# First experts, group 0: one weighing ahead of each gate from the fifth expert on, outputs two experts behind, choice steps spread over the gates

**Profile.** The page is one execution under the profiler, slowest core; times in us unless marked ns, Lnnn a source line. Parts: engine busy times, 40 slices in busy tenths (PEclk is TensorE's granted clock), DMA queues, the critical chain, the costliest instruction groups (busy, mean ns, idle before and its releaser), DMA issues.

```text
span 630.7 us, 10200 instructions
## 1 busy us (share of the span) xinstructions
PE 567.1 (90%) x3448; PEld 290.4 (46%) x3448; DVE 405.7 (64%) x1179; ACT 310.5 (49%) x559; POOL 280.8 (45%) x372
## 2 busy tenths in 40 slices
PE   7888795798999989999999999989899999997883
PEld 6676532673333323333335669633223333477542
DVE  5644689586779966866867854745478343547456
ACT  3325665437344443353355646573455555345574
POOL 6600714152433546698696500552244424325253
PEclk9998897579999989999999998998899999999786
DMA  4720000035335333424320100170532230000001
GB/s 122 136 48 2 2 0 2 0 68 128 78 74 131 67 76 100 101 69 113 87 68 13 23 1 1 39 163 0 117 74 62 71 77 9 1 2 1 2 2 68
DMA packets 33044, 34.61 MB, mean 55 GB/s; under 512 B 11304, under 2 KB 20544, under 8 KB 32928
## 3 DMA queue, kind: packets, MB, share of 16 engines
q1 hardware_dynamic: 32992, 33.95, 24.0%
HBM read 32.50 MB, written 1.44 MB: 54 GB/s over the span
## 4 chain that ended last, share of the span: by engine, by line
PE 47%; DVE 7%; POOL 4%; issue 2%; ACT 2%; DMA 1%; SPq 1%; DVEq 0%; POOLq 0%; ACTq 0%
PE ps L2718 9%; PE ps L2708 8%; PE ps L1995 4%; PE ps L1987 4%; PE ps L2061 4%; PE ps L2839 3%; PE ps L2431 3%; PE ps L3149 2%; POOL out_acc L1584 1%; PE ps L2407 1%; PE ps L2377 1%; PE ps L2421 1%; PE ps L3160 1%; SPq L376 1%; DVE ST L489 1%
## 5 line engine op out<-in xcount | busy, mean ns | idle before, releaser
L1584 POOL TENSOR_TENSOR out_acc<-out_acc,tok_tmp 128x512 f32<-128x512 f32 x88 | 113.3, 1288 | 151.5 <-DVE tok_tmp L2583 80.2
L1914 ACT ACTIVATE act_pair<-ps 128x1024 f32<-128x1024 f32 x64 | 65.5, 1023 | 106.0 <-PE ps L1987 106.0
L1987 PE MATMUL ps<-tokP,w_raw 64*128 64x512 f32 x256 | 69.7, 621 | 1.6 <-DVE XIN L1414 1.3
L1995 PE MATMUL ps<-tokP,w_raw 64*128 64x512 f32 x256 | 64.0, 612 | 1.2 <-DVE hid_four L1805 1.2
L2708 PE MATMUL ps<-tokP,w 64*128 64x512 f32 x256 | 64.1, 616 | 0.8 <-ACT hid_four L2649 0.4
L1811 DVE TENSOR_TENSOR tok_tmp<-ps,disp_all 128x512 f32<-128x512 f32 x60 | 41.1, 688 | 30.3 <-PE ps L2061 23.1
L2649 ACT ACTIVATE hid_four<-ps,b 128x1024 f32<-128x1024 f32 x32 | 34.0, 1111 | 33.7 <-PE ps L2708 31.1
L2583 DVE SCALAR_TENSOR_TENSOR tok_tmp<-ps,b,disp_all 128x512 f32<-128x512 f32 x28 | 21.0, 750 | 44.9 <-PE ps L2718 39.5
L509 POOL TENSOR_TENSOR nmean<-mean2x,neghalf 128x8 f32<-128x8 f32 x21 | 5.1, 245 | 91.7 <-DVE var L496 91.6
L2649 ACT ACTIVATE tok_split<-ps,b 128x1024 f32<-128x1024 f32 x32 | 33.9, 1110 | 23.3 <-PE ps L2708 23.3
L1805 DVE TENSOR_TENSOR tok_split<-act_pair,ps 128x1024 f32<-128x1024 f32 x32 | 38.9, 1214 | 9.8 <-ACT act_pair L1914 4.1
(11 more groups left out here) (462 smaller groups left out, 1058.6 us busy)
## 6 DMA issues: line engine op xcount, KB each, us to landing
disp_all<-disp_dram SPq DMA_DIRECT2D x44, 512.0 KB, 6.5
w_raw<-in_L_ffn_w SPq DMA_DIRECT2D x4, 512.0 KB, 9.1
disp_all<-disp_dram SPq DMA_DIRECT2D x4, 384.0 KB, 6.1
XIN<-in_x SPq DMA_DIRECT2D x4, 256.0 KB, 3.8
w_raw<-in_L_ffn_W SPq DMA_DIRECT2D x2, 512.0 KB, 6.0
out<-XIN SPq DMA_DIRECT2D x4, 256.0 KB, 2.2
fc_raw<-in_L_conv_upfc_w SPq DMA_DIRECT2D x1, 512.0 KB, 4.9
w<-in_L_ffn_w SPq DMA_DIRECT2D x1, 512.0 KB, 9.7
```

The costliest lines, as they stand in the source:

```text
L1584: pool.tensor_tensor(out_acc[i % 2][:, :], out_acc[i % 2][:, :], weighed[p % 2], ALU.add).then_inc(mm["acc"].sem, 1)
L1914: act.activation(act_pair[n % 2][:, :], ps[:, 0:2, :].rearrange("p r s -> p (r s)"), ACT.Silu).then_inc(mm["act"].sem, 1)
L1987: last = pe.matmul(ps[:, r, :], w12_raw[half(r), 0, e, :], tokP[half(r), i * CHUNK:(i + 1) * CHUNK], start=True, stop=True)
L1995: last = pe.matmul(ps[:, h2_bank(n) + r, :], w12_raw[half(r), 1, e, :], tokP[half(r), i * CHUNK:(i + 1) * CHUNK], start=True, stop=True)
```

**Starting point.**

| what | us |
|---|---|
| time, median of 3 runs (lowest, highest) | 632.49 (632.18, 633.23) |
| profiled execution, its own time | 632.51 |
| span of the profile | 630.7 |
| PE busy in the span | 567.1 (90%) |
| DVE, ACT, POOL busy | 405.7, 310.5, 280.8 |
| mean granted clock of PE | 0.939 of full |
| first and last matmul of `first` (L1987) start | 136.30, 333.8 |
| `first` of the fifth expert of group 0 starts | 149.33 |
| start of `first` of the pairs 14 of group 0 and 0 of group 1 | 187.54, 193.04 |
| granted clock 200 to 220 us, 220 to 240 us | 1.00, 0.91 |

**Computes.**

```python
logits = einsum('bsd,de->bse', x, gate_w) + gate_b      # 16 experts
top_probs, top_idx = top_k(softmax(logits), 2)
top_probs = top_probs / sum(top_probs)
dispatch = sum(one_hot(top_idx) * top_probs[..., None])
hidden = silu(einsum('bsd,edh->bseh', x, w1)) * einsum('bsd,edh->bseh', x, w2)
expert_out = einsum('bseh,eho->bseo', hidden, w3)
out = einsum('bseo,bse->bso', expert_out, dispatch)
```

**Patch.** In group 0, DVE weighs one output ahead of each gate from the fifth expert on (before: two at a time ahead of the seventh, eighth and ninth gates), does two choice steps behind each of these gates, and begins choice 2 there. PE makes one output an expert, two experts behind. The norms of ACT, the transposes and the logits of groups 1 to 3 come up to one expert earlier. PE's wait for the first step of choice 2 goes from ahead of `first` of the eleventh expert to ahead of its second `second`. Steps 1 to 4 of choice 2 move from group 1 into group 0, its tanh from the fifth to the third expert of group 1. In groups 1 to 3, the second `chunk_norm` of ACT stands behind the silu of expert 10 instead of expert 11.

```diff
@@ -1787,8 +1787,7 @@
 
             return 6 if n >= E1_PAIRED and n % 2 else 2
 
-        E1_FIRST_OUT = {1: (0,), 2: (1,), 6: (2, 3), 7: (4, 5), 8: (6,), 9: (7,)}
-        E1_FIRST_W = {6: (0, 1), 7: (2, 3), 8: (4, 5), 9: (6,)}
+        E1_FIRST_OUT = {1: 0, 2: 1, 4: 2, 5: 3, 6: 4, 7: 5, 8: 6, 9: 7}
 
         def e1_vector(dve):
 
@@ -1823,15 +1822,15 @@
                 gate(0, 1)
                 e1_bn(dve, 3)
                 for e in range(2, E1_PAIRED):
-                    for x in E1_FIRST_W.get(e, ()):
-                        weigh(0, x)
+                    if e >= 4:
+                        weigh(0, e - 4)
                     gate(0, e)
-                    for step in {5: (0, 1, 2), 6: (3, 4), 7: (5, 6), 8: (7, 8)}.get(e, ()):
-                        choose(dve, ch1, 1, step)
+                    if e >= 4:
+                        for step in (2 * e - 8, 2 * e - 7):
+                            choose(dve, ch1, 1, step)
+                choose(dve, ch1, 2, 0)
+                weigh(0, E1_PAIRED - 4)
                 weigh(0, E1_PAIRED - 3)
-                choose(dve, ch1, 2, 0)
-                for step in (9, 10):
-                    choose(dve, ch1, 1, step)
 
             def paired(i, e, prev):
 
@@ -1840,11 +1839,13 @@
                 gate(i, e)
                 if prev is None:
                     if e == E1_PAIRED:
-                        choose(dve, ch1, 1, 11)
+                        choose(dve, ch1, 1, 12)
                         weigh(i, e - 2)
+                    else:
+                        choose(dve, ch1, 2, 1 if e == 12 else 3)
                 else:
                     if prev == 0:
-                        for step in {0: (1, 2), 2: (5, 6), 8: (9, 10)}.get(e, ()):
+                        for step in {0: (5, 6), 2: (8, 9), 8: (11, 12)}.get(e, ()):
                             choose(dve, ch1, 2, step)
                     for step in {4: (0, 1, 2, 3), 6: (0, 1, 2, 3)}.get(e, ()):
                         chunk_stats(dve, 2 * prev + (e == 6), X, m["d_var"], step)
@@ -1855,15 +1856,16 @@
                 gate(i, e + 1)
                 if prev is None:
                     if e == E1_PAIRED:
-                        for step in (12, 13):
-                            choose(dve, ch1, 1, step)
+                        choose(dve, ch1, 1, 13)
+                    else:
+                        choose(dve, ch1, 2, 2 if e == 12 else 4)
                     for t in {12: (0, 1, 2, 3), 14: (4, 5, 6, 7, 8)}.get(e, ()):
                         dw_place(dve, t)
                 else:
                     for step in {4: (4, 5), 6: (4, 5)}.get(e, ()):
                         chunk_stats(dve, 2 * prev + (e == 6), X, m["d_var"], step)
                     if prev == 0:
-                        for step in {0: (3, 4), 2: (7, 8), 8: (11, 12, 13)}.get(e, ()):
+                        for step in {0: (7,), 2: (10,), 8: (13,)}.get(e, ()):
                             choose(dve, ch1, 2, step)
                     if prev == 0 and e == 10:
                         prep_gates(dve)
@@ -1915,29 +1917,25 @@
                     if prev is None:
                         if e == 1:
                             choice_scalar(act, ch1, 0)
-                            norm(1, low)
                         if e == 2:
                             choice_move(act, ch1, 0, 7)
-                            norm(1, high)
-                        if e in (3, 5, 8):
-                            tokens({3: 1, 5: 2, 8: 3}[e])
-                        if e in (3, 4):
-                            norm(2, low if e == 3 else high)
-                        if e in (6, 7):
-                            norm(3, low if e == 6 else high)
-                        if e == 9:
+                        if e in (3, 5, 7):
+                            tokens((e - 1) // 2)
+                        if e in (0, 1, 2, 3, 4, 6):
+                            norm(*{0: (1, low), 1: (1, high), 2: (2, low), 3: (2, high), 4: (3, low), 6: (3, high)}[e])
+                        if e == 8:
                             choice_scalar(act, ch1, 1)
                         if e == 12:
                             choice_move(act, ch1, 1, 5)
                         if e >= E1 - E2:
                             prep_scalar(act, e - (E1 - E2))
                         continue
-                    if prev == 0 and e == 4:
+                    if prev == 0 and e == 2:
                         choice_scalar(act, ch1, 2)
                     if prev == 0 and e == 10:
                         choice_move(act, ch1, 2, 5)
-                    if e in (9, 11):
-                        chunk_norm(act, 2 * prev + (e == 11), m["d_rstd"], m["d_u"])
+                    if e in (9, 10):
+                        chunk_norm(act, 2 * prev + (e == 10), m["d_rstd"], m["d_u"])
                     if e == 12:
                         d_padded(act, prev)
 
@@ -2007,14 +2005,13 @@
                         pe.wait_ge(*m["x3"](G))
                     if e == 2:
                         choice_transpose(pe, ch1, 0, 7)
-                    if e in (3, 5, 8):
-                        tr({3: 1, 5: 2, 8: 3}[e])
-                    if e in (4, 6, 9):
-                        logits({4: 1, 6: 2, 9: 3}[e])
+                    if e in (3, 5, 7):
+                        tr((e - 1) // 2)
+                    if e in (4, 6, 8):
+                        logits(e // 2 - 1)
                     second(0, e)
-                    for x in E1_FIRST_OUT.get(e, ()):
-                        e1_outp(pe, 0, x)
-                pe.wait_ge(*mm["lg_in"](3))
+                    if e in E1_FIRST_OUT:
+                        e1_outp(pe, 0, E1_FIRST_OUT[e])
 
             def paired(i, e, prev):
 
@@ -2030,6 +2027,8 @@
                     pe.wait_ge(*mm["w"](2 + i * E1 + 10))
                     d_tr(pe, prev)
                 second(i, e)
+                if prev is None and e == E1_PAIRED:
+                    pe.wait_ge(*mm["lg_in"](3))
                 second(i, e + 1)
                 first(i, e + 1)
                 if prev is None and e == E1_PAIRED:
```

**After the run.** New time over old: 1.0051, so slower.

The changed kernel takes 634.95 us (median of 20 runs, 632.83 to 636.91), the kernel before 631.42 (20 runs, 627.50 to 633.39). The ratio is 1.0051, with a 95% interval from 1.0039 to 1.0064: it is slower by half a per cent.

What follows compares the result with a forecast made beforehand. The prediction took PE to set the pace where the change acts. From 632.5 us it took 4.1 (group 0) and 3.0 (group 1), added 4.2 (norm) and 1.6 (clock): 631.2 us, between 628.6 and 634.3.

Steps and rivals of the forecast that it cites:

- The loss by the norm: Groups 2 and 3: second chunk norm, waiting for POOL's scale, delays expert 11's silu; 2.1 us a group lost, 4.2 together.
- The clock behind these waits: Groups 2 and 3: clock falling behind the new waits costs 1.8 us each, chance a bit under one half, 1.6 together.
- The gain in group 1: Wait for choice 2 at 224.84 shrinks by 1.2 us and the clock stays up, 1.8 more; together 3.0 us.
- the 1.8 us counted for the clock: Group 1: a wait for choice 2 half as long should keep the clock up behind it, saving 1.8 us.
- the gain of group 0: Group 0: 3 us from the fifth to eleventh expert plus about 1.1 us at choice 1's transpose, together 4.1 us.
- Its first term: Group 0, fifth to eleventh expert: PE takes 24.2 us for work of 21, so 3 us back are expected.
- The second term: Group 0: choice 1 has one step left behind its last gate, so its transpose waits about 1.1 us less.
- a way to 635.0 us: Strongest way to slower: both new norm waits lower the clock and group 1 keeps its slow stretch, 635.0 us.

**Why the prediction was wrong.**

The main cause of the measured outcome is the place of the second channel norm on ACT. It stands behind the silu of expert 10 instead of expert 11, and there it waits for a scale that POOL makes after seven additions: ACT stood idle for 3.27 us ahead of it in group 2. The silu of expert 11 waits behind it, and with it PE, 2.3 us in each of the last two groups. Behind three of the four such waits in the traces (two in the changed kernel, two with the early norm alone) PE then ran at half clock for some microseconds. With this norm put back alone the kernel took 628.44 us, 0.9956 of the kernel before, instead of 1.0051. The early norm alone in the kernel before took 639.02 us, 1.0126. With the norm left early and the scale made one addition sooner it was 629.34 us, 0.9954. So by the ratios the place of this norm costs 6.0 us (1.0051 less 0.9956), and the rest of the change wins 2.8 (0.9956). The prediction counted 5.8 us for the first and 7.1 us for the second: it was the gains that were too large.

Point by point, in the parts of the prediction:

- The loss by the norm, 2.1 us in each of groups 2 and 3 and none in group 1, was right in place and cause. Measured are 1.9 us a group beside the clock. Group 1 indeed lost nothing: with the early norm alone in the kernel before, the transposes of the normed tokens started at 232.57 us against 232.58.
- The clock behind these waits was given 1.6 us in all, at a bit under one half for each. Of the two waits in the changed trace one was followed by half speed (group 2: 3.55 us lost, 1.9 of them the wait), so that this trace has just the 1.6; with the early norm alone both were. By the ratios the norm costs 6.0 us, 2.2 more than its two waits, so the term was a little low on average, if that remainder is clock.
- The gain in group 1, 3.0 us, came as 2.6: the wait for choice 2 fell from 2.38 to 1.46 us, and the clock that had fallen behind it in the trace before stayed up. But the fall does not come behind this wait each time: it came in the two traces with the old order of group 0 (the kernel before, and that with the early norm alone) and not in a third. There, with the norm put back and choice 2 spread as before, PE waited 2.39 us again and the clock stayed up, and the median was only 0.9 us longer than with the norm put back alone. So the 1.8 us counted for the clock may be there in part only; how often it falls in the kernel before was not measured.
- The step that failed is the gain of group 0, put at 4.1 us, which measured 1.4. Its first term was that PE has 21 us of work in the 24.2 us from the fifth expert to the eleventh, so that 3 us can be won. But the waits in these 24.2 us were only two, 0.81 and 1.30 us, 2.1 in all (the first stands in the row below; the other is ahead of the eleventh expert, at 173.57). In the changed kernel PE runs there without a wait and still needs 22.66 us, so 1.6 us were won. An expert without side work takes 2.93 us, which makes 17.6 for the six, where 18 blocks of 0.94 are 16.9. The transposes and logits, put at 4 us, add 5.1: an expert with transposes takes 3.71 us, one with logits 4.04 to 4.14, and there are two and three of these. The second term, 1.1 us at the transpose of choice 1, was 0.5 us in that wait (1.30 to 0.77), and a new wait of 0.81 us for a weighed output took it back: that pair of experts lost 0.73 us and the next piece won 0.52.

The row of the wait of 0.81 us in the kernel before, and those of the tenth expert, without side work, and of the eleventh in the changed kernel:

```profile
156.60 1.05 PE L1973 MATMUL ps<-gw_both,tokP 128*128 128x32 f32 x8 [0.81 <-DVE XIN L1414]
```

```profile
171.72 1.13 PE L1985 MATMUL ps<-tokP,w_raw 64*128 64x512 f32 x4
...
174.65 1.13 PE L1985 MATMUL ps<-tokP,w_raw 64*128 64x512 f32 x4
```

The new wait of 0.81 us, at 181.04 us ahead of an output block, can be read from the changed trace. The two outputs of experts 8 and 9 are weighed behind the choice step 12, and that step's first operation took 1.29 us where its second took 0.28. These are rows of the timelines of DVE, and then of POOL, in the changed kernel:

```profile
178.68 1.29 DVE L1447 TENSOR_TENSOR XIN<-XIN,r 128x128 f32<-128x128 f32 x1
179.89 0.28 DVE L1448 TENSOR_TENSOR XIN<-XIN,r 128x128 f32<-128x128 f32 x1
180.20 1.29 DVE L1810 TENSOR_TENSOR tok_tmp<-ps,disp_all 128x512 f32<-128x512 f32 x2
...
182.53 1.27 DVE L1453 TENSOR_TENSOR XIN<-XIN 128x128 f32<-128x128 f32 x1
```

```profile
177.11 2.70 POOL L1584 TENSOR_TENSOR out_acc<-out_acc,tok_tmp 128x512 f32<-128x512 f32 x2 [2.39 <-DVE tok_tmp L1810]
180.97 2.68 POOL L1584 TENSOR_TENSOR out_acc<-out_acc,tok_tmp 128x512 f32<-128x512 f32 x2 [1.16 <-DVE tok_tmp L1810]
```

Both long operations end within 0.2 us of the end of POOL's pair of additions, at 179.81 and 183.65. The operations of DVE that read PSUM beside these additions keep their usual length. In the kernel before, the first of the two was long as well, beside a pair of additions, but stood behind the weighing, and the second ran between two additions and took 0.29 us. These are its rows, of DVE and then of POOL:

```profile
180.93 1.06 DVE L1447 TENSOR_TENSOR XIN<-XIN,r 128x128 f32<-128x128 f32 x1
...
182.23 0.29 DVE L1453 TENSOR_TENSOR XIN<-XIN 128x128 f32<-128x128 f32 x1
```

```profile
179.16 2.69 POOL L1584 TENSOR_TENSOR out_acc<-out_acc,tok_tmp 128x512 f32<-128x512 f32 x2 [4.63 <-DVE tok_tmp L1811]
183.20 1.27 POOL L1584 TENSOR_TENSOR out_acc<-out_acc,tok_tmp 128x512 f32<-128x512 f32 x1 [1.35 <-DVE tok_tmp L1811]
```

The Trainium skill, page "SBUF — State Buffer", section "Who interferes with whom", says that a DVE instruction with two inputs in SBUF contends with a GpSimd instruction that reads SBUF, because the second input comes through a read interface that both share. The traces agree with it. No run here changes this overlap alone, so that it makes the wait of 0.81 us is argued and not shown.

From the first expert to the last, the profiled execution of the changed kernel is 1.4 us longer than that of the kernel before: 1.4 and 2.6 us won in groups 0 and 1, 5.4 lost in groups 2 and 3, where 1.3 us of gain were predicted. The 2.7 us between are the miss of group 0; a miss of 0.4 us in group 1 and one of 0.4 in the waits behind the norm cancel. By the medians the change costs 3.5 us, by the ratio 3.2 (1.0051 of 631.42). That is about 2 us more than the traces show. One fall of the clock in group 1, which the trace before has and its other executions need not have, would be of this size; that is not shown.

The forecast named a way to 635.0 us, close to the measured 634.95: both norm waits lower the clock, and the stretch of half clock in group 1 stays. The changed trace did not go that way. It has one fall behind the norm waits and none in group 1, and the missing time is in group 0. So the nearness of that number is luck as far as this trace shows.

**What to carry to other kernels.**

An engine whose work is in a fixed order hands every wait on to all that stands behind: an operation off the critical path may only stand ahead of one that is on it if its input is there by then. So read, for each operation that is moved forward, when its input lands, here 3.27 us after ACT would have begun, and move the producer along with it. A gain from filling idle time is at most the idle time of the bottleneck engine: measure the work of the stretch from a full piece of it, with its side jobs, and subtract, before counting on more. Here 3 us were counted on where the waits listed were 2.1, and 1.6 came back.

**What the runs showed of the hardware.**

- Behind a wait of PE of 2.3 to 2.4 us the clock fell from full to half in five of seven cases over these traces (three of them in the kernel with the early norm alone), behind a wait of 1.46 or 1.47 us in none of three. In the 20 us in front of each of the seven no wait of PE over 0.2 us is listed. In four of the five falls eight matmuls of 512 columns then took 3.20 to 3.62 us instead of 1.88 to 1.99; in the fifth the blocks ahead of them were already slow (four in 1.82 us). The granted clock was 0.62 in 225 to 229.5 us of the kernel before and 0.60 in 280 to 284 us of the changed one, and a fall cost 1.6 to 1.7 us.
- The same wait of 2.4 us on the same transpose was followed by half speed in two kernels and not in a third. The Trainium skill, page "TensorE: Matmul & The Clock Gate", part 1, section "What's actually happening", says of the change from half to full clock that its point varies from run to run for the same kernel, because it isn't tied to the kernel's start. The falls here would go along with that, but each kernel was profiled once, so no run here shows it for one kernel.
- Small DVE operations with both inputs in SBUF, 0.28 to 0.29 us alone, took 1.27 and 1.29 us beside an addition of POOL.
- The same program ahead of the experts took 136.3, 136.3, 136.3, 137.5, 138.2 and 139.0 us in six traces. A difference of 2.7 us in one pair of traces means nothing on a kernel like this until the place where it arises has been found.
